# Attention weights normalised on GpSimd before they are turned, in a two-layer graph transformer

## The chip, the cores and the metric

The kernel runs on the 8 cores of one Trainium2 chip. Each core has an eighth of the batch (8 of 64 graphs) and all the weights; the cores don't talk to each other. The metric is the device time in microseconds of the slowest core. All times below are microseconds unless marked ns.

## The reference, cut to what matters

`x` is 64 graphs of 128 nodes with 256 features, `adj` one 128x128 adjacency matrix for all. Two pre-norm layers follow each other:

```python
h = relu(layernorm(x))
x = x + gat(h, W, a, beta, adj)          # one head: masked softmax over a 128x128 matrix, elu
h = relu(layernorm(x))
q, k, v = split(h @ w_qkv)               # 8 heads of 32 columns
attn = softmax(where(adj == 0, -inf, q @ k.T * scale))
o = (attn @ v) @ w_proj + b_proj
x = x + o + layernorm(o) * gamma + beta
```

The part that the change touches is the softmax of the second layer. The kernel computes `p = exp(...)` without dividing, keeps the row sums, and has to bring in 1/sum somewhere between `p` and the projection by `w_proj`.

## The kernel before

A graph is called a unit; a core has units 0 to 7, in four groups of two. Nothing loops on the chip: every engine has its program written out as a list of calls, unit by unit, in an order set by hand-written lists, and the engines meet through semaphores. A table such as `P_TURNS` gives for each step its turn on its engine, and that is the value that others wait for. The order of the calls on each of the engines is therefore the schedule, and an instruction that waits holds up all behind it on its engine. PSUM has 8 banks, and tables such as `Z_BANK`, `AV_BANK`, `PT_BANK` say which bank each step uses; many of TensorE's explicit waits only keep a bank from being overwritten too early.

First layer, for each unit: statistics (`layer_stats`, `layer_moments` on VectorE, `add_eps` and `inverse_std` on GpSimd), `centred`, a turn on TensorE (`z_turn(0, u)`), `h_copy` with ReLU on ScalarE, `gat_product` (L361), `hw_copy`, `s2_turn` (L380), `leaky`, `e0_masked`, `p0_exp`, `inverse_0`, `p0_scale` (GpSimd L1311 or ScalarE L746), `p0_turn` (L387), `p0_t_copy`, `att0` (L391), `h_exp` (L750), `elu_low` (L982), `elu_high` (L988). The result is `x1`. `keep_warm` (L491) issues products of zeros where TensorE would otherwise have nothing to do.

Second layer: statistics of `x1`, `norm` (VectorE L944 or GpSimd L1295), `z_turn(1, u)` (L355), then a split of the values in two parts, `h_high` on ScalarE and `h_low` on VectorE (L951), and of the weights (`wq_high`, `wq_low` on GpSimd L1259 or VectorE). `q_product`, `k_product` and `v_product` of a group are 12 products each (L314). Then for each unit:

- `scores` (TensorE, L441), `maxima` (VectorE, L1011: mask and row minimum, four instructions for each half unit), `p_exp` (ScalarE, L772: four exponentials for each half, with row sums),
- `p_turn` (TensorE, L449: a half of `p` is turned in four 128x128 pieces), `p_t_copy` (ScalarE L780 or VectorE L1019), `av` (TensorE, L466),
- beside that the way of the sums: `inverse` (VectorE, L1023), `inv_spread` (VectorE L1027, GpSimd L1306: each of the 8 inverse sums is written 32 times, giving 128x256), `inv_turn` (TensorE, L477, two turns), `inv_copy` (ScalarE L784, VectorE L1031), and `normalise` (VectorE, L1039: the output of `av` times the turned inverses gives `o_t`),
- `proj` (TensorE, L482 for the bias, L485 for the product), last statistics, `centre` (L1044), `residual` (L1051), then on GpSimd `add_eps` (L1271), `inverse_std` (L1284), `scale_y` (L1317), `add_residual` (L1322), and the store. For unit 7 VectorE's `result` (L1058) stands in place of the last two.

`x1_beta` (GpSimd, L1301) adds a 256-wide row to a group's 128x512 values; it is the one 128x512 step with two inputs in GpSimd's second-layer list besides `wq_low`.

Of the kernel before, what the change touches and what calls it, by code (L numbers as in the profile page):

```python
# [21 lines left out]
def turns(*order):  # L22
# [4 lines left out]
P0_POOL = turns(0, 2, 5, 6, 7)  # L27
P0_ACT = turns(1, 3, 4)
WQ_LOW_POOL = turns(0, 1)
WQ_LOW_DVE = turns(2)  # L30
V_ACT = turns(0, 1, 3)
V_DVE = turns(2)
Q_ACT = turns(0, 1, 2)
Q_DVE = turns(3)
K_ACT = turns(0, 2)
K_DVE = turns(1, 3)
P_T_ACT = turns((0, 1), (0, 0), (1, 0), (1, 1), (2, 1), (3, 1), (4, 0), (4, 1), (5, 1), (2, 0), (6, 0), (7, 1))
P_T_DVE = turns((3, 0), (5, 0), (6, 1), (7, 0))
INV_T_ACT = turns(3, 4, 2, 6, 7)
INV_T_DVE = turns(0, 1, 5)  # L40
POOL_RESULTS = turns(0, 1, 3, 4, 5, 2, 6)
DVE_RESULTS = turns(7)
INV_REP_POOL = turns(5, 6, 7)
INV_REP_DVE = turns(0, 1, 2, 3, 4)
GAT_PRODUCTS = turns(0, 1, 3, 2, 5, 4, 6, 7)
S2_TURNS = turns(0, 1, 3, 2, 5, 4, 6, 7)
P0_TURNS = turns(0, 1, 2, 3, 4, 5, 6, 7)
ATT0S = turns(0, 1, 2, 3, 4, 5, 6, 7)
Q_PRODUCTS = turns(0, 1, 2, 3)
K_PRODUCTS = turns(0, 1, 2, 3)  # L50
V_PRODUCTS = turns(0, 1, 2, 3)
SCORES = turns(0, 1, 2, 3, 4, 5, 7, 6)
P_TURNS = turns((0, 1), (0, 0), (1, 0), (1, 1), (2, 1), (3, 0), (3, 1), (4, 0), (4, 1), (5, 1), (5, 0), (2, 0), (6, 1), (6, 0), (7, 1), (7, 0))
INV_TURNS = turns(0, 1, 3, 4, 2, 5, 6, 7)
AVS = turns(0, 1, 3, 4, 5, 2, 6, 7)
PROJS = turns(0, 1, 3, 4, 5, 2, 6, 7)
HS = turns(0, 1, 3, 2, 4, 5, 6, 7)
HW_COPIES = turns(0, 1, 3, 2, 5, 4, 6, 7)
LEAKYS = turns(0, 1, 3, 2, 5, 4, 6, 7)
P0_EXPS = turns(0, 1, 3, 2, 5, 4, 6, 7)  # L60
H_EXPS = turns(0, 1, 2, 3, 4, 5, 6, 7)
WQ_HIGHS = turns(0, 1, 2)
H_HIGHS = turns(0, 1, 3, 2, 5, 4, 7, 6)
P_EXPS = turns((0, 1), (0, 0), (1, 0), (1, 1), (2, 1), (2, 0), (3, 0), (3, 1), (4, 0), (4, 1), (5, 0), (5, 1), (7, 0), (6, 1), (6, 0), (7, 1))
MASKED_E0 = turns(0, 1, 3, 2, 5, 6, 4, 7)
MAXIMA_0 = {0: 1, 1: 2, 2: 3, 3: 3, 4: 4, 5: 4, 6: 5, 7: 5}
INVERSES_0 = {0: 1, 1: 2, 2: 3, 3: 3, 4: 4, 5: 4, 6: 5, 7: 5}
P0_T_COPIES = turns(0, 1, 2, 3, 4, 5, 6, 7)
ELU_LOWS = turns(0, 1, 2, 3, 4, 5, 6, 7)
X1S = turns(0, 1, 2, 3, 4, 5, 6, 7)  # L70
H_LOWS = turns(0, 1, 3, 2, 5, 4, 7, 6)
MAXIMA = turns((0, 1), (0, 0), (1, 0), (1, 1), (2, 1), (2, 0), (3, 0), (3, 1), (4, 0), (4, 1), (5, 0), (5, 1), (7, 0), (7, 1), (6, 1), (6, 0))
INVERSES = turns(0, 1, 2, 3, 4, 5, 6, 7)
NORMALISED = turns(0, 1, 3, 4, 5, 2, 6, 7)
# [38 lines left out]

def gat_transformer(nc, x, adj, gat_w, gat_a, gat_beta, w_qkv, w_proj, b_proj, ln_gamma, ln_beta, out):
# [14 lines left out]
    with ExitStack() as ctx:  # L129
# [70 lines left out]
        sums = per_unit("sums", [P, H])  # L200
        inv_sum = per_unit("inv_sum", [P, H])
# [67 lines left out]
        def _(sp):  # L269
# [38 lines left out]
        def _(pe):  # L308
# [186 lines left out]
            w_turn()  # L495
# [936 lines left out]
```

## Time and profile before

| what | us |
|---|---|
| median of 3 runs (lowest, highest) | 80.71 (80.4, 85.29) |
| the profiled execution, its own time | 80.35 |
| span of its slowest core, first to last instruction | 78.5 |
| spans of the 8 cores | 77.4 to 78.5 |

The trace shows the slowest core of one execution. The 1.85 between its time and its span lie around the span: the start, and the end of the last store. TensorE's granted clock was 0.988 to 1.000 of full speed on the cores, 0.998 on the one shown. A matmul written once in the program is two instructions in the trace (fp32 operands), so the x of a TensorE row is twice the number of calls. Matmuls overlap: what one costs is the spacing of their starts, as the chain of waits has it, and not the mean duration of a group.

### The profile page before, as it was taken

How to read it: one execution, taken by the hardware profiler on the slowest of the kernel's cores; microseconds unless marked ns; L12 is line 12 of the kernel's file. 1: busy time of each engine (PE TensorE's matmuls, PEld its weight loads, DVE VectorE, ACT ScalarE, POOL GpSimd, SP SyncE). 2: the span in 40 equal slices, each digit the busy share in tenths (PEclk: the TensorE clock that was granted, in tenths of full speed). 3: DMA queues.
4: the chain of work that ended last, by engine and by line, in shares of the span. 5: the costliest groups of instructions: out<-in, count | busy, mean ns of one | idle time of the engine just before them, and what ended most of it. 6: DMA issues, size and time to landing. Idle time of an engine off the chain costs nothing.

```text
span 78.5 us, 2089 instructions; the slowest of 8 cores (77.4 to 78.5 us)
## 1 busy us (share of the span) xinstructions
PE 71.6 (91%) x647; PEld 57.2 (73%) x647; DVE 62.0 (79%) x301; ACT 58.2 (74%) x220; POOL 40.4 (51%) x88
## 2 busy tenths in 40 slices
PE   4989998999999998999999999999999999999600
PEld 1345876786869976989689988897978887885400
DVE  3073388688599679999879979998989998996670
ACT  0424359999996779699999999998898899942000
POOL 5249043719861996026702983032400838699850
PEclk9999999999999999999999999999999999999999
DMA  0889923400000000000000001000110010201211
GB/s 2 223 201 275 284 117 115 140 14 0 13 4 0 0 0 0 0 0 8 4 0 0 0 4 56 19 0 0 43 36 0 0 66 9 71 0 61 73 67 67
DMA packets 3525, 3.87 MB, mean 49 GB/s; under 512 B 310, under 2 KB 3258, under 8 KB 3514
## 3 DMA queue, kind: packets, MB, share of 16 engines
q1 hardware_dynamic: 2676, 3.02, 13.0%
q10 hardware_dynamic: 838, 0.72, 3.1%
q8 instruction: 5, 0.08, 0.5%
q14 instruction: 6, 0.05, 0.2%
HBM read 2.69 MB, written 1.05 MB: 48 GB/s over the span
## 4 chain that ended last, share of the span: by engine, by line
PE 63%; POOL 11%; DVE 8%; DMA 5%; ACT 5%; issue 4%; POOLq 1%
PE bank L314 17%; PE bank L361 7%; PE bank L449 6%; PE score L441 6%; PE bank L485 6%; DMA wx<-in_L_gnn_W_dram 5%; PE bank L466 4%; PE bank L391 4%; PE bank L491 3%; POOL rstd L1284 3%; PE bank L355 2%; POOL exp_h L1317 2%; ACT hw L730 2%; PE bank L477 2%; POOL exp_h L1322 2%
## 5 line engine op out<-in xcount | busy, mean ns | idle before, releaser
L772 ACT ACTIVATE p<-masked,neg_max 128x128 f32<-128x128 f32 x64 | 24.8, 393 | 1.4 <-DVE neg_max L1011 1.4
L1011 DVE CUSTOM_DVE_ANT_0 masked<-score,mask_add 128x128 f32<-128x128 f32 x64 | 14.5, 284 | 1.4 <-PE score L441 1.2
L772 ACT ACTIVATION_READ_ACCUMULATOR p<-masked,neg_max 128x1 f32 x64 | 12.2, 191 | 0.0
L1284 POOL TENSOR_TENSOR rstd<-var_eps,minus_half 128x1 f32<-128x1 f32 (+1 forms) x18 | 10.9, 608 | 0.9
L1301 POOL TENSOR_TENSOR xs<-x,lnb_m 128x512 f32<-128x512 f32 x4 | 5.1, 1279 | 10.3 <-DVE x L982 6.2
L1271 POOL TENSOR_TENSOR var_eps<-moments,eps 128x1 f32<-128x1 f32 (+1 forms) x18 | 3.7, 203 | 11.8 <-DVE moments L932 11.8
L314 PE MATMUL bank<-h_hi,wq_lo 128*128 128x256 f32 x28 | 8.4, 299 | 0.0
L485 PE MATMUL bank<-wp,inv_t 128*128 128x256 f32 x32 | 8.2, 379 | 0.0
L314 PE MATMUL bank<-h_hi,wq_hi 128*128 128x256 f32 x28 | 7.9, 281 | 0.0
L314 PE MATMUL bank<-h_lo,wq_hi 128*128 128x256 f32 x28 | 7.9, 280 | 0.0
L491 PE MATMUL bank<-warm 128*128 128x512 bf16 x15 | 6.3, 542 | 1.4 <-DVE warm L1061 1.2
L449 PE MATMUL bank<-ident,p 128*128 128x128 f32 x48 | 7.2, 277 | 0.0
L361 PE MATMUL bank<-wx,h 128*128 128x258 f32 x28 | 6.8, 380 | 0.0
L780 ACT ACTIVATE p_t<-bank 128x512 f32<-128x512 f32 x10 | 5.9, 586 | 0.4 <-PE bank L449 0.3
L449 PEld LDWEIGHTS bank<-ident,p 128*128 128x128 f32 x48 | 5.4, 140 | 1.0 <-issue 0.4
L926 DVE BATCH_NORM_STATS2 stats<-xs 128x6 f32<-128x256 f32 x8 | 3.2, 418 | 3.6 <-DMA xs<-in_x_dram 3.6
L361 PEld LDWEIGHTS bank<-wx,h 128*128 128x128 f32 x28 | 5.3, 191 | 0.8
L485 PEld LDWEIGHTS bank<-wp,inv_t 128*128 128x128 f32 x32 | 5.5, 190 | 0.4
L441 PE MATMUL score<-k,q 32*128 32x128 f32 x128 | 5.8, 296 | 0.0
L314 PEld LDWEIGHTS bank<-h_hi,wq_lo 128*128 128x128 f32 x28 | 5.3, 189 | 0.3 <-issue 0.3
L441 PEld LDWEIGHTS score<-k,q 32*128 32x128 f32 x128 | 4.3, 185 | 1.6 <-issue 1.4
L1317 POOL TENSOR_TENSOR exp_h<-exp_h,rstd 128x256 f32<-128x256 f32 x7 | 4.3, 613 | 2.2 <-DVE exp_h L1044 1.8
(126 smaller groups left out, 204.2 us busy)
## 6 DMA issues: line engine op xcount, KB each, us to landing
out_dram<-exp_h SPq DMA_DIRECT2D x7, 128.0 KB, 1.7
wq<-in_L_gnn_w_qkv_dram SPq DMA_DIRECT2D x1, 768.0 KB, 9.1
xs<-in_x_dram SPq DMA_DIRECT2D x2, 256.0 KB, 6.1
xs<-in_x_dram SPq DMA_DIRECT2D x2, 128.0 KB, 3.7
wx<-in_L_gnn_W_dram ACTq DMA_DIRECT2D x1, 256.0 KB, 4.2
xs<-in_x_dram ACTq DMA_DIRECT2D x1, 256.0 KB, 8.4
wp<-in_L_gnn_w_proj_dram SPq DMA_DIRECT2D x1, 256.0 KB, 2.8
lnb<-in_L_gnn_ln_beta_dram SPq DMA_DIRECT2D x1, 128.0 KB, 2.7
```

What stands on the lines that cost most here:

```text
L314: mm = pe.matmul(dst, lhs(i, c), rhs(j, c), start=(n == 0), stop=(n == 3 * C - 1))
L361: mm = pe.matmul(bk[HW_BANK[u]][:, first:last], h[g][:, c, b * N:(b + 1) * N], wx[:, c, first:last], start=(c == 0), stop=(c == C - 1))
L441: mm = pe.matmul(bk[j][:, c * N:(c + 1) * N], q[g][rows, c, tok], k[g][rows, c, tok], start=True, stop=True)
L449: mm = pe.transpose(dst[:, i, :], p[u % NP][:, s * HC + i, :], ident[:, :])
L485: mm = pe.matmul(dst, o_t[u][:, c * N:(c + 1) * N], wp[:, c, :], start=False, stop=(c == C - 1))
L491: pe.matmul(bk[bank][:, :], warm[:, 0:P], warm[:, :], start=True, stop=True)
L772: ins = act.activation(p[u % NP][:, at, :], masked[u % 2][:, at, :], ACT.Exp, scale=-1.0, bias=neg_max[u][:, s, j, c:c + 1], accum_out=sum ...
L780: act.activation(p_t[u % NP][:, s * HC:(s + 1) * HC, :], heads(bk[PT_BANK[u, s]])[:, :, :], ACT.Copy).then_inc(p_t_act, 1)
L1011: ins = dve.tensor_tensor_reduce(masked[u % 2][:, s * HC + j * C + c, :], src[:, j, c, :], mask_add[:, :], 1.0, HIGHEST, ALU.add, ALU.min, ...
L1284: pool.tensor_tensor(rstd[k][g][:, cols], var_eps[k][g][:, cols], minus_half[:, cols], ALU.pow).then_inc(rstd_ready[k], 1)
L1301: pool.tensor_tensor(xs[g][:, :, :], x1[g][:, :, :], lnb_m1[:, :].unsqueeze(1).broadcast_to([P, PAIR, D]), ALU.add).then_inc(x1b_ready, 1)
L1317: pool.tensor_tensor(y[u][:, :], y[u][:, :], rstd[2][g][:, b:b + 1].broadcast_to([P, D]), ALU.mult).then_inc(y_scaled, 1)
```

## The change

For units 0 to 5 the division moves. VectorE computes the inverse sums of each half as soon as that half's exponentials are there (`half_inverse`), and GpSimd multiplies the half of `p` (128x512, in place) by them (`p_norm`), so that TensorE turns weights that are already normalised. `inv_spread`, `inv_turn`, `inv_copy` and `normalise` are gone for these units, and a plain copy of `av`'s output (`o_t_copy`, ScalarE for units 1, 3, 4, 5, VectorE for 0 and 2) gives `o_t`. Units 6 and 7 keep the old way. All the orders and the banks are new.

```diff
+P_NORMED = turns((0, 0), (0, 1), (1, 1), (1, 0), (2, 1), (2, 0), (3, 0), (3, 1), (4, 0), (4, 1), (5, 1), (5, 0))
-INV_TURNS = turns(0, 1, 3, 4, 2, 5, 6, 7)
+INV_TURNS = turns(6, 7)
...
             def p_turn(u, s):
-                pe.wait_ge(p_ready, P_EXPS[u, s])
+                if (u, s) in P_NORMED:
+                    pe.wait_ge(p_normed, P_NORMED[u, s])
+                else:
+                    pe.wait_ge(p_ready, P_EXPS[u, s])
...
+            def o_t_copy(u):
+                act.wait_ge(av_done, AVS[u])
+                act.activation(o_t[u][:, :], bk[AV_BANK[u]][:, 0:C * N], ACT.Copy).then_inc(o_t_act, 1)
...
+            def half_inverse(u, s):
+
+                dve.wait_ge(p_ready, P_EXPS[u, s])
+                half = slice(s * (HC // HALF), (s + 1) * (HC // HALF))
+                dve.reciprocal(inv_sum[u][:, :].rearrange("p (c j) -> p c j", c=C)[:, :, half],
+                               sums[u][:, :].rearrange("p (c j) -> p c j", c=C)[:, :, half]).then_inc(p_inv_ready, 1)
...
+            def p_norm(u, s):
+                pool.wait_ge(p_inv_ready, P_INVERSES[u, s])
+                half = slice(s * (HC // HALF), (s + 1) * (HC // HALF))
+                inv = inv_sum[u][:, :].rearrange("p (c j) -> p j c", c=C)[:, half, :]
+                dst = p[u % NP][:, s * HC:(s + 1) * HC, :].rearrange("p (j c) n -> p j c n", c=C)
+                pool.tensor_tensor(dst, dst, inv.unsqueeze(3).broadcast_to([P, HC // HALF, C, N]), ALU.mult).then_inc(p_normed, 1)
```

Three places show how the orders move. First GpSimd's list in the second layer, around the step that adds the row to group 3 (`xs_3`, L1301 before, L1315 after). Before, it reads:

```order
L1301 TENSOR_TENSOR xs<-x_2,lnb_m 128x512
L1277 TENSOR_TENSOR neg_mean<-moments_2,minus_one 128x2
L1271 TENSOR_TENSOR var_eps_2<-moments_2,eps 128x2
L1284 TENSOR_TENSOR rstd_2<-var_eps_2,minus_half 128x2
L1295 TENSOR_SCALAR z<-x_2,neg_mean,rstd_2 128x256 x2
L1301 TENSOR_TENSOR xs<-x_3,lnb_m 128x512
L1271 TENSOR_TENSOR var_eps_0<-moments_0,eps 128x1
L1271 TENSOR_TENSOR var_eps_3<-moments_3,eps 128x2
```

After, with `p_norm` as L1323 and `norm` as L1309:

```order
L1323 TENSOR_TENSOR p0<-p0,inv_sum0 128x512
L1309 TENSOR_SCALAR z4<-x1_2,neg_mean2,rstd1_2 128x256
L1309 TENSOR_SCALAR z5<-x1_2,neg_mean2,rstd1_2 128x256
L1315 TENSOR_TENSOR xs3<-x1_3,lnb_m1 128x512
L1323 TENSOR_TENSOR p0<-p0,inv_sum0 128x512
L1323 TENSOR_TENSOR p1<-p1,inv_sum1 128x512 x2
L1323 TENSOR_TENSOR p2<-p2,inv_sum2 128x512 x2
L1315 TENSOR_TENSOR xs1<-x1_1,lnb_m1 128x512
L1323 TENSOR_TENSOR p3<-p3,inv_sum3 128x512
L1285 TENSOR_TENSOR var_eps1_3<-moments1_3,eps 128x2
```

Seven `p_norm` now stand between and around the old steps, two row additions have moved behind the first of them, and `norm` of units 6 and 7, three rows further down, comes behind the seventh.

Second, TensorE ahead of the second layer's first product. Before (`p_t` are the turned weights of the first layer, the last row is the first of `q_product(0)`):

```order
L387 MATMUL bank<-ident,p_2 128x128
L387 MATMUL score<-ident,p_3 128x128
L355 MATMUL score<-ident,z 128x128 x2
L391 MATMUL bank<-hw,p_t 128x256 x2
L314 MATMUL bank<-h_hi,wq_lo 128x256
```

After:

```order
L361 MATMUL bank4<-ident,z1 128x128 x2
L393 MATMUL bank6<-ident,p0_5 128x128
L393 MATMUL bank7<-ident,p0_4 128x128
L361 MATMUL score0<-ident,z0 128x128 x2
L397 MATMUL bank6<-hw5,p0_t5 128x256
L397 MATMUL bank7<-hw4,p0_t4 128x256
L386 MATMUL bank5<-ident,hw7 128x128
L320 MATMUL bank4<-h_hi0,wq_lo0 128x256
```

The first layer's products of units 4 and 5 (L391, now L397) and the `s2_turn` of unit 7 have moved ahead of `q_product(0)`; before they stood behind it, and `v_product(0)` stood third where it now comes after scores of three units.

Third, TensorE near the end, from the turn of unit 5's second half on. Before (L477 is `inv_turn`):

```order
L449 MATMUL bank6<-ident,p1 128x128 x4
L477 MATMUL bank5<-ident,inv_rep2 128x128 x2
L477 MATMUL bank7<-ident,inv_rep5 128x128 x2
L449 MATMUL score1<-ident,p2 128x128 x8
L466 MATMUL bank7<-p_t1,v2 32x128 x8
L466 MATMUL bank5<-p_t2,v1 32x128 x8
L482 MATMUL bank7<-bias_parts,pick 128x256
L485 MATMUL bank7<-wp,inv_t5 128x256 x2
```

After (L458 is `p_turn`, L475 `av`, L491 and L497 `proj`, L447 `scores`):

```order
L458 MATMUL bank7<-ident,p1 128x128 x4
L491 MATMUL bank6<-bias_parts,pick 128x256
L497 MATMUL bank6<-wp,inv_t4 128x256 x2
L475 MATMUL bank7<-p_t1,v2 32x128 x8
L447 MATMUL score0<-k3,q3 128x128 x2
```

The turns of the inverses are gone, and the last `scores` of the program come after `av` of unit 5, where before they stood ahead of the whole piece.

## Rows read from the trace of the kernel before

**Rows 1.** The page, busy time of each engine over the span.

```profile
PE 71.6 (91%) x647; PEld 57.2 (73%) x647; DVE 62.0 (79%) x301; ACT 58.2 (74%) x220; POOL 40.4 (51%) x88
```

**Rows 2.** Busy time by stretch: PE, PEld, DVE, ACT, POOL, clock, DMA share, GB/s.

```profile
12.76:23.12 10.36, 10.22 (x55) 7.95 (x54) 8.06 (x37) 9.92 (x33) 7.16 (x14) 1.00 0.18 54
...
29.94:65.68 35.74, 35.74 (x410) 30.86 (x413) 33.32 (x186) 33.55 (x142) 14.30 (x29) 1.00 0.04 13
65.68:76.40 10.72, 7.94 (x84) 5.88 (x75) 8.82 (x25) 4.35 (x18) 8.85 (x19) 1.00 0.15 51
```

**Rows 3.** The chain that ended last, 12.76 to 45: start, us, what.

```profile
12.76 1.74 PE bank L361 x8
...
19.11 0.34 PE bank L491
...
24.52 0.33 DVE x L988
...
30.82 2.90 PE bank L314 x24
33.72 0.66 PE score L441 x16
...
35.40 0.43 PE bank L391 x2
...
37.38 0.22 PE bank L477 x2
...
38.09 0.57 PE bank L466 x16
...
40.54 0.12 PE bank L482
40.66 0.86 PE bank L485 x4
...
43.43 0.44 PE bank L449 x4
```

**Rows 4.** The same chain, 54 to the end.

```profile
54.53 0.37 PE bank L477 x2
...
57.30 0.34 PE bank L477 x2
...
63.60 0.44 PE bank L477 x4
...
65.70 0.43 DVE inv_t L1039
...
68.97 0.40 POOL inv_rep L1306
```

**Rows 5.** GpSimd's groups by line: busy us, mean ns of one | idle before.

```profile
L1284 POOL TENSOR_TENSOR rstd<-var_eps,minus_half 128x1 f32<-128x1 f32 (+1 forms) x18 | 10.9, 608 | 0.9
L1271 POOL TENSOR_TENSOR var_eps<-moments,eps 128x1 f32<-128x1 f32 (+1 forms) x18 | 3.7, 203 | 11.8 <-DVE moments L932 11.8
L1322 POOL TENSOR_TENSOR exp_h<-exp_h,z 128x256 f32<-128x256 f32 x7 | 5.1, 731 | 0.5
L1317 POOL TENSOR_TENSOR exp_h<-exp_h,rstd 128x256 f32<-128x256 f32 x7 | 4.3, 613 | 2.2 <-DVE exp_h L1044 1.8
L1295 POOL TENSOR_SCALAR z<-x,neg_mean,rstd 128x256 f32<-128x256 f32 x4 | 2.3, 583 | 0.3
L1289 POOL TENSOR_SCALAR z<-xs,moments 128x256 f32<-128x256 f32 x1 | 1.1, 1142 | 0.0
```

**Rows 6.** GpSimd in order of time: start, us, operation, idle before.

```profile
34.78 1.28 POOL L1301 TENSOR_TENSOR xs<-x,lnb_m 128x512 f32<-128x512 f32 x1 [4.07 <-issue]
```

**Rows 7.** The tile inv_rep, VectorE's line: duration ns min/median/max, first and last start.

```profile
L1027 DVE COPY inv_rep<-inv_sum x5: 281/293/403, 35.8 to 56.9; 128x256 f32<-128x256 f32 x5
```

**Rows 8.** TensorE in order of time: the first product of `q_product(0)`.

```profile
23.12 0.36 PE L314 MATMUL bank<-h_hi,wq_lo 128*128 128x256 f32 x1
```

**Rows 9.** ScalarE in order of time: the last exponential of the program.

```profile
67.70 0.39 ACT L772 ACTIVATE p<-masked,neg_max 128x128 f32<-128x128 f32 x1
```

More of the change, by code:

```diff
@@ L549, in _ @@
+            pe.wait_ge(leaky_ready, LEAKYS[4])
+            att0(2)
+            gat_product(7)
+            z_turn(1, 1)
+            pe.wait_ge(x1_ready, X1S[3])
+            p0_turn(5)
+            pe.wait_ge(x1_ready, X1S[2])
+            p0_turn(4)
+            z_turn(1, 0)
+            att0(5)
+            att0(4)
+            s2_turn(7)
             wait_wq(0)
@@ new lines, in _ @@
+            pe.wait_ge(max_ready, MAXIMA[1, 0])
+            scores(2)
+            pe.wait_ge(v_dve, V_DVE[1])
+            z_turn(1, 5)
+            v_product(0)
+            pe.wait_ge(p_t_act, P_T_ACT[0, 0])
+            p_turn(0, 1)
+            pe.wait_ge(max_ready, MAXIMA[2, 0])
+            scores(3)
+            wait_h1(2)
+            q_product(2)
+            pe.wait_ge(p_t_dve, P_T_DVE[0, 1])
+            p_turn(1, 0)
+            k_product(2)
+            pe.wait_ge(q_act, Q_ACT[2])
@@ L599, in _ @@
+            z_turn(1, 7)
             pe.wait_ge(pool_const, 2)
@@ L1125, in _ @@
[L1125 to L1130 removed]
+            e0_masked(7)
+            elu_low(5)
+            negate_max_0(6, 7)
+            elu_low(4)
+            elu_high(5)
+            elu_high(4)
+            inverse_0(6, 7)
+            norm(3)
+            q_copy(0)
+            p0_t_copy(7)
+            layer_stats(1, 5)
+            p0_t_copy(6)
+            h_low(2)
@@ L1146, in _ @@
-            maxima(1, 0)
-            inverse(0)
-            layer_stats(1, 5)
-            inv_spread(0)
-            p0_t_copy(7)
-            layer_moments(1, 4, 5)
-            maxima(1, 1)
-            elu_low(6)
-            inv_copy(0)
-            elu_high(6)
-            normalise(0)
-            layer_stats(1, 6)
-            maxima(2, 1)
-            h_low(5)
-            h_low(4)
-            elu_low(7)
+            elu_low(7)
+            elu_low(6)
+            elu_high(7)
+            half_inverse(0, 0)
@@ new lines, in _ @@
+            elu_high(6)
+            q_copy(1)
+            maxima(1, 1)
+            maxima(1, 0)
+            v_copy(1)
+            half_inverse(0, 1)
+            layer_stats(1, 6)
+            half_inverse(1, 1)
+            maxima(2, 1)
+            maxima(2, 0)
+            h_low(4)
+            h_low(5)
+            half_inverse(1, 0)
+            p_t_copy(0, 1)
+            maxima(3, 1)
+            half_inverse(2, 1)
+            maxima(3, 0)
+            v_copy(0)
+            half_inverse(2, 0)
@@ L1162, in _ @@
+            p_t_copy(1, 0)
+            layer_stats(1, 7)
+            k_copy(2)
+            p_t_copy(2, 1)
+            half_inverse(3, 0)
+            layer_moments(1, 6, 7)
+            v_copy(2)
+            half_inverse(3, 1)
+            maxima(4, 1)
+            maxima(4, 0)
+            o_t_copy(0)
+            bias_low()
+            maxima(5, 1)
+            half_inverse(4, 0)
+            h_low(6)
+            h_low(7)
+            residual(0)
             layer_stats(2, 0)
-            elu_high(7)
@@ L1164, in _ @@
             layer_moments(2, 0)
-            layer_stats(1, 7)
-            maxima(2, 0)
-            inverse(1)
-            layer_moments(1, 6, 7)
-            inv_spread(1)
-            dve.wait_ge(ln_loaded, 32)
-            centre(0)
-            residual(0)
-            inv_copy(1)
-            norm(6)
-            maxima(3, 0)
-            h_low(7)
-            inverse(2)
-            maxima(3, 1)
-            v_copy(2)
-            normalise(1)
-            h_low(6)
-            maxima(4, 0)
```

746 lines of the change are left out of this document (355 added, 391 removed).

## The prediction

> **What bounds the kernel now.** I read the busy shares first. TensorE is busy 91% of the span, VectorE 79%, ScalarE 74%, GpSimd 51% [rows 1]. So TensorE is the first suspect and GpSimd has room, but an average over stages says little. The windows by stage say more [rows 2]. From 29.94 to 65.68 TensorE is busy in all 35.74 us; ScalarE (33.55) and VectorE (33.32) are close behind, and GpSimd works 14.30. In that stretch a step taken off TensorE is worth what it costs, as long as nobody else is made to take 2 us more. Before it, 12.76 to 23.12, every engine has holes and the time is made by chains from one engine to the next. After 65.68 TensorE is busy 7.94 of 10.72: there the ends of the units wait for each other. The clock is at its upper level in these three windows (1.00 of full speed, 2.4 GHz), so it plays no part now.
>
> The chain of waits gives the prices on TensorE as spacings of starts [rows 3]: a q, k or v product 1.42 to 1.45 (2.90 for two), scores 0.66, `p_turn` 0.44, `av` 0.57, `proj` 0.98 (0.12 and 0.86), one `att0` 0.43, a first-layer product 0.87 (1.74 for two), one keep-warm product 0.34. A single fp32 turn is 0.11 (`inv_turn` has two in 0.22), `z_turn` is 0.22.
>
> **The change part by part, on TensorE.** Six `inv_turn` go. They are five pieces of the chain: two of 0.22 (one is shown [rows 3]), then 0.37, 0.34 and 0.44 for units 2 and 5 together [rows 4]. Sum 1.59, all of it in the stretch where TensorE never rests: **-1.6**. The longer pieces hold small gaps around the turn; pure issue would be 6 x 0.22 = 1.3.
>
> **The front.** The orders before `q_product(0)` are new and this costs. Before, that product starts at 23.12 [rows 8]. After, from `gat_product` of unit 2 on (it starts near 12.75 by my count, as the pair at 12.76 does now) stand 6 first-layer products (5.2), 6 `z_turn` (1.3), 6 single turns of scores sums (0.66), 6 `p0_turn` (0.66), 6 `att0` (2.6) and 2 keep-warm products (0.7): 11.1, so 23.9 at the earliest. Before, the same stretch had 4 `att0`, 4 `p0_turn`, 5 `s2_turn`; thus 2 x 0.43 + 2 x 0.11 + 0.11 = 1.19 was only moved forward, and is no loss. But the last links are on VectorE. I followed the lists: `att0` of units 0 and 1 ends near 18.1, `att0(3)` near 21.4, its exponential near 21.8; then VectorE has in a row two `elu_low`, an inverse, two `elu_high`, two statistics, two `p0_t_copy` and two `h_low` ahead of `q_product(0)`. At 0.33 for a 128x256 step [rows 3], 0.2 for a copy, 0.15 for the inverse and 0.3 of waiting for ScalarE that is 8 x 0.33 + 0.4 + 0.15 + 0.3 = 3.5: 25.3, and the product at 25.5. That is 2.4 later than now, of which 1.19 comes back: **+1.2**. Bounds: 0 (23.9, only TensorE's own work) and +2.5 (each of the three links that I took as free, GpSimd's `norm`, ScalarE's `h_high`, the `p0_exp` of unit 5, adds 0.4).
>
> **The middle.** Between `scores(0)` and `k_product(1)` TensorE now also does first-layer work, with holes: about 2.2 us for about 1.4 of work, ahead of the 30.82 of [rows 3]. After, all of that is ahead of `scores(0)` and I find 0.4 of hole: **-0.4**. In the stretch itself VectorE gets 4 more copies of q, k, v and 2 more of `p_t` (0.6 each) and loses 5 `inv_spread` to 1 (0.29 each [rows 7]), 2 `inv_copy`, 4 of 8 `normalise` and 3 of 4 `norm`: nearly even. ScalarE loses three q, k, v copies net, two of `p_t` and 4 of 5 `inv_copy`, and gets 4 `o_t_copy`: 2.4 less, hidden under TensorE. Inverses by halves are 12 short steps for 6.
>
> **GpSimd** gets 12 `p_norm`. Neither such an operation nor a busy GpSimd in this stretch is in the trace. Nearest is `x1_beta`: 128x512, two inputs, one of them repeated, 1.28 [rows 6]. From the 128x256 steps, the one with a repeated factor takes 0.613 and the plain one 0.731 [rows 5]; in that ratio `p_norm` would be 1.07. The upper end is 2.6: `centred` on GpSimd took 1.142 where `norm`, the same size and kind, took 0.583 on the mean [rows 5], twice as long. I take 1.28, as size, inputs and form are `x1_beta`'s. From `p_norm(0, 0)` to the end of `p_norm(5, 0)` GpSimd then has 12 x 1.28 = 15.4, two `x1_beta` 2.6, four `norm` 2.3 (0.58), one `scale_y` 0.6, three `inverse_std` at 0.608 and four sums of 128x1 or 128x2 at 0.203 [rows 5]: 23.5. `scores(0)` starts near 30.4; four `maxima` and the exponentials of the half follow, so `p_norm(0, 0)` starts near 33.7 and the last ends at 57.2 if it never waits. TensorE reaches `p_turn(5, 0)` 28.6 after 30.4 (9 products, 7 scores, 11 `p_turn`, 4 `av`, 3 `proj`, 4 `z_turn`, from the prices above), at 59.0. So the queue has some 2 to spare at its end, but it is 90% full, and on the way several arrivals are within 0.3 of the moment TensorE wants them: `p_turn(0, 1)`, `(1, 0)`, `(3, 0)`, and the `z_turn` of unit 6, whose `norm` is queued behind seven `p_norm`. I put **+0.2** for these. Behind each waiting `p_turn` stands the whole of TensorE.
>
> A page of the Trainium skill speaks against loading GpSimd, and here the row comes first: VectorE's copy beside the 1.28 step at 34.78 [rows 6] is the one at 35.8 that took 0.403 where the others took 0.281 to 0.293 [rows 7], a delay of 0.12. By the Trainium skill (SBUF — State Buffer, "Who interferes with whom") GpSimd and VectorE share a port pair, and the instruction that issues second waits for the whole of the first, if VectorE's has two inputs in SBUF or is a fast copy. By that rule the few such steps that fall beside a `p_norm` (`bias_low` is one) could each stand up to 1.28, and the sum would be some 0.5 to 1 higher; by the row it stays as it is. Most of VectorE's steps there read PSUM.
>
> **The tail.** Now `normalise(5)` holds TensorE for 0.43 and its hand-overs [rows 4]; `o_t_copy(5)` comes long before its `proj`. The spreading of unit 7's sums waits in GpSimd's queue until 68.97 and takes 0.40 [rows 4]; it moves to VectorE (0.29 [rows 7]) with nothing ahead of it. And after the last exponential, which ends near 68.1 [rows 9], one `p_turn` less (0.44) is left. Some of these overlap: **-0.9**.
>
> **Sum:** -1.6 + 1.2 - 0.4 + 0.2 - 0.9 = -1.5. From the profiled 80.35 that is 78.85, say **78.9**. The median of the runs shown is 80.71, 0.4% above the profiled execution, so a run of the changed kernel may as well show 79.2. A difference under 2%, 1.6 us, is about what a measurement of this kernel can't tell from none.
>
> **The rivals.**
> - *The front is not late.* If `q_product(0)` starts near 24.2, with TensorE's own work as its bound, the +1.2 goes: 80.35 - 2.7 = 77.6. For it: the moved work is paid anyway. Against: six steps with hand-overs between five engines that must all be on time.
> - *No gain.* The front costs its upper end, +2.5 in place of +1.2, or the zero-slack arrivals cost 0.2 each time in place of once: 80.2. For it: ScalarE is busy 9.92 of 10.36 in the front window [rows 2] and gets three `p0_scale` more there.
> - *GpSimd becomes the bound* (the slower side). The place is its queue from `p_norm(0, 0)` to `p_norm(5, 0)`. Its slack is about 2.0 and the gain to eat is 1.5, so with 12 steps the change turns to a loss from 1.28 + 3.5 / 12 = 1.57 a step, and to over 2% slower from 1.57 + 1.6 / 12 = 1.70. At 1.9, within the bounds above, it is 12 x 0.62 - 2.0 = 5.4 more: 84.3. For it: a four-dimensional form that no row shows. Against: all seven repeated-factor steps took 0.613, and one 128x512 step 1.28 beside a busy VectorE.
>
> **How the numbers follow.** My forecast gets 0.48, the front that is not late 0.22, no gain 0.18, GpSimd as bound 0.12. The forecast lies just on the bound of 2% (78.7 by the profiled execution, 79.1 by the median), so I give 0.47 of it to faster: 0.48 x 0.47 + 0.22 = 0.45 faster, 0.12 slower, the rest 0.43 the same. The range leaves out the worst of GpSimd's case and the best of the first rival: 77.2 to 81.1.
>
> **What would show it.** In the changed profile: 4 `inv_turn` rows in place of 16 matmul instructions; `p_norm` as 12 rows of 1.2 to 1.35; `q_product(0)` near 25.5; TensorE busy without holes from about 31 to 62; the last exponential near 67.5. Wrong is the front if that product starts below 24.5 or above 26.5; wrong is GpSimd's cover if TensorE's idle time before `p_turn` ends in `p_norm` for over 0.5 in all; the whole prediction is wrong if `p_norm` takes 1.57 or more, or if the clock falls from its upper level in the holes of the front, of which this trace has no instance.

## The result, and the profile after

The changed kernel takes 80.19 us (median of 9 runs) where the kernel before took 82.11 us beside it; the ratio is **0.9951, 95% interval 0.993 to 0.9971**. The medians lie further apart because some runs of the kernel before were disturbed, and the ratio leaves those out. It is 0.5% faster, no change by the bound of 2%. The forecast was 78.9 us, 1.8% faster. The profiled execution took 79.97 us with a span of 78.2 us, 0.38 us less than before's 80.35.

The page of the changed kernel, busy time of each engine over the span, and its granted clock in 40 slices:

```profile
PE 71.1 (91%) x637; PEld 56.7 (73%) x637; DVE 62.9 (81%) x299; ACT 55.9 (71%) x217; POOL 53.8 (69%) x99
...
PEclk9999999999999999999999999999999999999975
```

GpSimd went from 40.4 to 53.8 us busy [rows 1], ScalarE lost 2.3, TensorE only 0.5. The same three stretches as in [rows 2], bounded by the same events (start:end, length, then busy time of PE, PEld, DVE, ACT, POOL, clock, DMA share, GB/s):

```profile
12.76:25.67 12.91, 12.01 (x62) 9.05 (x62) 10.85 (x51) 12.35 (x43) 8.86 (x18) 1.00 0.21 43
31.18:60.86 29.68, 29.68 (x342) 26.47 (x342) 28.18 (x158) 25.18 (x112) 24.20 (x33) 1.00 0.02 7
60.86:75.99 15.13, 12.35 (x137) 9.37 (x136) 12.81 (x52) 9.03 (x39) 11.38 (x23) 0.97 0.16 54
```

The 0.97 of the last stretch costs nothing: the granted clock is 1.00 up to TensorE's last end at 73.90 and falls behind it (mean 0.64 from there on).

`q_product(0)` starts at 25.67, where it was 23.12 [rows 8]. From there TensorE hardly rests: one window from that product to its last end shows it, and the same window of the kernel before:

```profile
25.67:73.90 48.23, 47.54 (x526) 40.57 (x526) 44.30 (x223) 38.95 (x165) 38.36 (x60) 1.00 0.05 18
```

```profile
23.12:74.27 51.15, 50.22 (x546) 42.67 (x545) 45.94 (x236) 43.16 (x176) 26.28 (x50) 1.00 0.05 17
```

Of 48.23 us TensorE is busy 47.54. Of the 0.69 of rest, 0.55 is one hole near the very end. That is the hole ahead of the last `proj`, at 72.65; the row with a wait before it is a whole stretch away, in the front, at 23.61 (TensorE in order of time: start, us, operation, idle before and what ended it):

```profile
23.61 0.59 PE L393 MATMUL bank<-ident,p 128*128 128x128 f32 x2 [0.71 <-ACT p L750]
...
72.65 0.39 PE L491 MATMUL bank<-bias_parts,pick 128*128 128x256 f32 x1 [0.55 <-DVE inv_t L1055]
```

One caution: in this view a matmul of q, k or v lasts 0.28 us while the next starts 0.12 us behind it, so a short delay hides under such an overlap, wholly or in part, and doesn't count as rest. Two such delays come up under e4.

The window from the first gapless moment to TensorE's last end turned out to be the key view, and it was there before the prediction too: [rows 2] gave the last stretch 7.94 busy of 10.72 and I read hand-overs into the difference, though 2.1 of the 2.8 us lie behind TensorE's last end and 0.55 in that one hole.

The chain of waits of the changed kernel tells another story about 60.9 to 68.4 (start, us, what):

```profile
60.94 0.59 ACT p_t L784
...
66.89 1.55 ACT p L776 x8
```

By it ScalarE's last exponentials set the end, and ScalarE's one long hole seems to be to blame:

```profile
59.89 0.39 ACT L788 ACTIVATE inv_t<-bank 128x256 f32<-128x256 f32 x1 [2.73 <-PE bank L475]
```

That gave **theory T**, with which the experiments began: the tail is bound by ScalarE, which idles in its queue at `o_t_copy(4)`, so relief of TensorE can't reach the end. **Rival R1**: TensorE is the bound up to the end, and the front's lateness alone ate the gain. **Rival R2**: waits for `p_norm` ate it.

The new work, GpSimd's rows by line; the twelve `p_norm` start between 34.4 and 57.5:

```profile
L1323 POOL TENSOR_TENSOR p<-p,inv_sum 128x512 f32<-128x512 f32 x12 | 12.6, 1050 | 4.1 <-DVE inv_sum L1030 4.1
L1315 POOL TENSOR_TENSOR xs<-x,lnb_m 128x512 f32<-128x512 f32 x4 | 5.1, 1283 | 0.0
```

### The profile page after: what moved, and what is told of

Read it like the earlier page. It is cut to its first block, busy times and chain, and to the rows that moved or that the text cites. A ratio compares the mean times of both kernels' runs of the same rounds, so it can differ in the third digit from the quotient of the medians.

```text
span 78.2 us, 2070 instructions; the slowest of 8 cores (77.2 to 78.2 us)
## 1 busy us (share of the span) xinstructions
PE 71.1 (91%) x637; PEld 56.7 (73%) x637; DVE 62.9 (81%) x299; ACT 55.9 (71%) x217; POOL 53.8 (69%) x99
## 3 DMA queue, kind: packets, MB, share of 16 engines
HBM read 2.69 MB, written 1.05 MB: 48 GB/s over the span
## 4 chain that ended last, share of the span: by engine, by line
PE 72%; ACT 13%; DVE 4%; issue 3%; POOL 3%; POOLq 1%; ACTq 0%
PE bank L320 21%; PE bank L503 8%; ACT p L776 7%; PE bank L458 7%; PE score L447 6%; PE bank L367 6%; PE bank L497 4%; PE bank L397 4%; PE bank L361 4%; PE bank L475 3%; ACT p L744 2%; PE bank L338 1%; ACT p_t L784 1%; PE bank L491 1%; PE bank L386 1%
## 5 line engine op out<-in xcount | busy, mean ns | idle before, releaser
L1323 POOL TENSOR_TENSOR p<-p,inv_sum 128x512 f32<-128x512 f32 x12 | 12.6, 1050 | 4.1 <-DVE inv_sum L1030 4.1
L1285 POOL TENSOR_TENSOR var_eps<-moments,eps 128x1 f32<-128x1 f32 (+1 forms) x18 | 4.2, 231 | 9.3 <-DVE moments L937 8.9
L320 PE MATMUL bank<-h_hi,wq_lo 128*128 128x256 f32 x32 | 9.6, 301 | 0.1
L320 PE MATMUL bank<-h_lo,wq_hi 128*128 128x256 f32 x32 | 9.0, 281 | 0.0
L320 PE MATMUL bank<-h_hi,wq_hi 128*128 128x256 f32 x32 | 9.0, 281 | 0.0
L458 PE MATMUL bank<-ident,p 128*128 128x128 f32 x60 | 8.4, 274 | 0.0
L497 PE MATMUL bank<-wp,inv_t 128*128 128x256 f32 x32 | 8.2, 379 | 0.0
L458 PEld LDWEIGHTS bank<-ident,p 128*128 128x128 f32 x60 | 6.8, 141 | 0.5 <-issue 0.2
L320 PEld LDWEIGHTS bank<-h_hi,wq_lo 128*128 128x128 f32 x32 | 6.0, 189 | 0.7 <-issue 0.5
L320 PEld LDWEIGHTS bank<-h_lo,wq_hi 128*128 128x128 f32 x32 | 6.1, 190 | 0.0
L320 PEld LDWEIGHTS bank<-h_hi,wq_hi 128*128 128x128 f32 x32 | 6.1, 189 | 0.0
L447 PE MATMUL score<-k,q 32*128 32x128 f32 x128 | 5.8, 296 | 0.0
L497 PEld LDWEIGHTS bank<-wp,inv_t 128*128 128x128 f32 x32 | 5.5, 190 | 0.4
L447 PEld LDWEIGHTS score<-k,q 32*128 32x128 f32 x128 | 4.3, 185 | 1.6 <-issue 1.0
```

The costliest lines, as they stand in the source:

```text
L320: mm = pe.matmul(dst, lhs(i, c), rhs(j, c), start=(n == 0), stop=(n == 3 * C - 1))
L447: mm = pe.matmul(bk[j][:, c * N:(c + 1) * N], q[g][rows, c, tok], k[g][rows, c, tok], start=True, stop=True)
L497: mm = pe.matmul(dst, o_t[u][:, c * N:(c + 1) * N], wp[:, c, :], start=False, stop=(c == C - 1))
L1285: pool.tensor_tensor(var_eps[k][g][:, cols], moments[k][g][:, cols, 1], eps[:, cols], ALU.add).then_inc(eps_added[k], 1)
L1323: pool.tensor_tensor(dst, dst, inv.unsqueeze(3).broadcast_to([P, HC // HALF, C, N]), ALU.mult).then_inc(p_normed, 1)
```

## The experiments

Each run is compared with runs of the kernel before on the same chip. Two numbers more come from each profile, read from the time lines of all eight cores: the mean start of `q_product(0)`, and the mean time from there to the end of the last result (**rest**). In one kernel the rest differs between cores by at most 0.16 us (f3, b3 and b4, with their falls of the clock or waits, apart), while `q_product(0)` differs by about 1 us in the changed kernel, and already its first `gat_product` does (8.66 to 9.62). So the rest shows 0.1 us where the ratios show 0.3%. The profiles of e2, s1, s1b, s2 and b4 have cores whose `q_product(0)` is 1.5 to 4 us late; the rest is free of that.

| run | ratio (95%) | q_product(0) | rest |
|---|---|---|---|
| before | 1 | 22.63 | 53.24 |
| changed | 0.9951 (0.993 to 0.9971) | 25.32 | 50.29 |
| a0, changed again | 0.9951 (0.9923 to 0.998) | 25.18 | 50.27 |
| e1 | 0.9987 (0.9963 to 1.0011) | 25.51 | 50.28 |
| e2 | 0.9997 (0.9969 to 1.0024) | 25.99 | 50.39 |
| e3 | 0.9932 (0.9902 to 0.9962) | 25.05 | 50.17 |
| e4 | 0.9874 (0.9843 to 0.9905) | 25.36 | 49.81 |
| e5 | 1.0032 (1.0011 to 1.0054) | 25.33 | 51.06 |
| e6 | 1.0089 (1.0052 to 1.0126) | 25.40 | 51.39 |
| b1 | 0.9961 (0.9936 to 0.9986) | 22.59 | 53.09 |
| b2 | 0.9951 (0.9924 to 0.9978) | 22.67 | 52.71 |
| a1 | 1.0137 (1.0088 to 1.0186) | 25.25 | 51.91 |
| b3 | 1.1599 (1.1546 to 1.1653) | 22.41 | 65.87 |
| b4 | 1.0962 (1.0807 to 1.1116) | 23.81 | 60.67 |
| f3 | 1.0309 (1.0258 to 1.036) | 24.76 | 53.33 |
| g1 | 1.0147 (1.0102 to 1.0192) | 25.14 | 51.91 |
| s1 | 0.988 (0.9827 to 0.9934) | 25.40 | 50.26 |
| s1b | 0.9944 (0.9913 to 0.9974) | 25.19 | 50.26 |
| s2 | 1.0169 (1.0063 to 1.0275) | 25.41 | 50.26 |
| c1 | 0.9897 (0.9868 to 0.9925) | 25.09 | 50.28 |

### Who sets the tail: e3, b1, a1

e3 (and b1, the same in the kernel before):

```
 def p_exp(u, s):
+    if (u, s) == (6, 1):   # one 128x32 and one 128x4 exponential, then return
```

> The changed kernel with the exponentials of the half (6, 1) cut from four of 128x128 with sums (some 1.55 us of ScalarE) to one of 128x32 and one of 128x4 (some 0.35 us); this half of unit 6 is not computed. Theory T (from scores(6) on, the last four halves of exponentials on ScalarE are the chain that sets the end): the last exponential ends about 1.2 us earlier than 68.33 and the time falls by 0.9 to 1.2 us, ratio 0.980 to 0.984. Rival R1 (TensorE is the bound up to the end, and the front's lateness alone ate the gain): TensorE's work is unchanged and the time falls by less than 0.3 us, ratio 0.991 or above.

> The kernel before with the exponentials of the half (6, 1) cut in the same way (some 1.55 us of ScalarE to some 0.35 us; this half is not computed). If the end of the kernel before is set by ScalarE's last exponentials as well (theory T, by which the relief of TensorE never could reach the end alone): the time falls by 0.7 to 1.2 us, ratio 0.985 to 0.991. If TensorE's total sets the end of before (rival R1): ratio 0.996 to 1.000.

1.2 us off ScalarE's last stretch shorten the rest by 0.12 in the changed kernel and by 0.15 in the one before. Theory T asked for 0.9 to 1.2 and falls; the chain of waits named ScalarE because an exponential was the last arrival, while TensorE had other work all that time. a1 asks the same of TensorE:

```
 def av(u):
+    if u < 6:
+        for c in range(C):
+            pe.transpose(bk[AV_BANK[u]][:, c * N:(c + 1) * N], ident[:, :], ident[:, :])
```

> The changed kernel with the six inv_turn put back as dummies: two transposes of the identity ahead of each av of units 0 to 5, into the bank that av writes next, with no wait and no reader; in the kernel before these six took 1.59 us. Rival R1 (TensorE is gapless from q_product(0) to its last product, so each piece of its work counts in full): +1.3 to +1.6 us on the changed kernel, ratio 1.011 to 1.015. Theory T in what is left of it (part of TensorE's work lies in the shade of ScalarE's last exponentials): +0.2 to +0.9 us, ratio 0.998 to 1.006.

Rest +1.62, time +1.5 us (1.0137 less 0.9951). R1 holds: behind `q_product(0)` TensorE's work counts in full, the six removed turns among it.

### Orders at the tail: e5, e6

> The changed kernel with scores(6) put earlier in TensorE's order (q_product(3) ahead of p_turn(4,0), scores(6) ahead of proj(3)) and q_copy(3) moved ahead of p_t_copy(4,0) on VectorE; no work is added or taken away. Theory T (the place of the last group's scores in TensorE's order, and not TensorE's total, decides when the last exponentials begin): scores(6) begins 0.7 to 1.2 us before 58.52, the hole of 2.73 us on ScalarE shrinks, the last exponential ends 0.3 to 0.9 us earlier, ratio 0.984 to 0.991. Rival R1 (TensorE is the bound up to the end): ratio unchanged, 0.994 to 0.996. Rival O (ScalarE's order, in which o_t_copy(4) and two p_t copies stand ahead of p_exp(6,1), holds the exponentials whatever scores(6) does): scores(6) earlier, but p_exp(6,1) still at 61.2 to 61.4 and no gain.

> The changed kernel with p_exp(6,1) ahead of p_t_copy(5,1) and p_t_copy(5,0) in ScalarE's order. Theory T: p_exp(6,1) begins at about 60.3 in place of 61.41, the copies come 1.6 us later, and the sum of ScalarE's work behind its hole is unchanged (it is idle 0.17 us less), so the last exponential moves by under 0.3 us; av(5) comes later: ratio 0.992 to 0.998. Rival O (the two copies ahead of p_exp(6,1) are what makes the last exponentials late): the last exponential ends 0.7 to 1.1 us earlier, ratio 0.983 to 0.988.

Both missed: no work was added, and both are slower, by 0.8 and 1.1 us of rest, which no branch had. Rival O of e5 comes nearest: `scores(6)` came 32.4 us behind `q_product(0)` where it had been 32.85, and nothing was gained. Each run opened a hole on the engine that has none to spare; in e5 TensorE waits for `q_copy(3)` (0.35), and ScalarE's hole grew to 3.47. In e6 `av(5)` waits for the copies that now stand behind the exponentials (TensorE in order of time):

```profile
63.40 0.65 PE L475 MATMUL bank<-p_t,v 128*32 128x128 f32 x16 [1.16 <-ACT p_t L784]
```

### What the mechanism costs: e4, g1, b2, b3, b4

e4 leaves out `p_norm` and `half_inverse`; TensorE's turns wait for `p_ready`.

> The changed kernel without the twelve products of p by the inverse sums on GpSimd and without the twelve half inverses on VectorE; the attention of units 0 to 5 stays unnormalised, and TensorE's turns of p wait for the exponentials directly. Theory T (the way over GpSimd costs TensorE nearly nothing): the time falls by at most 0.2 us, ratio 0.993 to 0.996. Rival R2 (p_norm's waits or its shared port with VectorE ate the gain): the time falls by 0.5 us or more, ratio 0.989 or below, and TensorE is ahead by as much at 60.9.

The rest shrinks by 0.48 us, the ratio by 0.8%: more than theory T's 0.2 and R2's size, but not R2's place, since at 60.9 TensorE is ahead by 0.16 and not by 0.5. From `q_product(0)` on both kernels have the same 526 matmuls in the same order, so their starts can be laid side by side. In the mean over the eight cores they part at two matmuls only, by 0.15 and by 0.34, and both are the first of a `proj`. No turn of p starts later behind its `p_norm` than without it, so R2's first half, waits for `p_norm`, falls.

The first place is `proj(0)`, which needs VectorE's `bias_low`, a 1x256 step. In the changed kernel that step stands beside GpSimd's `p_norm(3, 1)` of 49.03 to 50.08; then the same place in e4 (L491 and L488 are the first product of `proj(0)`):

```profile
49.26 1.10 DVE L917 TENSOR_TENSOR bias_parts<-bias_rows,bias_parts 1x256 fp32r<-1x256 f32 x1
50.16 0.44 PE L361 MATMUL bank<-ident,z 128*128 128x128 f32 x2
50.50 0.36 PE L491 MATMUL bank<-bias_parts,pick 128*128 128x256 f32 x1
```

```profile
49.24 0.41 DVE L914 TENSOR_TENSOR bias_parts<-bias_rows,bias_parts 1x256 fp32r<-1x256 f32 x1
50.14 0.44 PE L361 MATMUL bank<-ident,z 128*128 128x128 f32 x2
50.33 0.36 PE L488 MATMUL bank<-bias_parts,pick 128*128 128x256 f32 x1
```

`bias_low` stands 0.69 us longer and ends 0.28 after `p_norm`'s end, and on all eight cores `proj(0)` starts 0.15 behind it (0.67 in e4, where something else releases it). By the Trainium skill (SBUF — State Buffer, "Who interferes with whom") the second of the pair waits for the whole of the first; this trace agrees, and the row of 0.12 by which I went had been a copy, not such a step. In a1 and g1 `bias_low` falls otherwise, takes 0.87 and 0.60, and TensorE has 0.16 back at this place.

The second place is `proj(6)`, at 70.28. It needs VectorE's `normalise(6)`, ahead of which VectorE stands still for 0.25 in the changed kernel and not in e4:

```profile
69.80 0.42 DVE L1055 TENSOR_TENSOR inv_t<-bank,inv_t 128x256 f32<-128x256 f32 x1 [0.25 <-issue]
```

```profile
69.30 0.41 DVE L1052 TENSOR_TENSOR inv_t<-bank,inv_t 128x256 f32<-128x256 f32 x1
```

The profile shows nothing that VectorE waits for there, and the last `p_norm` ended 11 us earlier. The 0.25 to 0.27 stands on every core of every run that has the new orders together with `p_norm`, and neither in e4 nor in the kernel before. It comes and goes with the mechanism in these orders; why is open.

g1 puts a dummy product of 128x256 ahead of each `p_norm`:

> The changed kernel with a dummy product of 128x256 (about 0.61 us) ahead of each of the twelve p_norm on GpSimd, 7.3 us more in its queue, and nothing else. By the prediction's rival on GpSimd (slack of about 2.0 us, the rest on the path): the time grows by 12 x 0.61 - 2.0 - 2.8 (the difference of 1.28 to 1.05, twelve times) = 2.5 us, ratio about 1.026. If the slack was gone already (theory P: p_norm holds TensorE by 0.5 us as it is): +4 to +7 us, ratio 1.045 to 1.08. If GpSimd's waits absorb it (it waited 4.1 us for the inverse sums): under +1 us, ratio under 1.008.

7.3 us more in the queue lengthen the rest by 1.62 only, so 5.7 us of slack were there at 1.05 us a step, 2.9 at the 1.28 of the forecast. GpSimd's wait for the inverse sums (4.1) took up most of them. The result lies between the branches (2.5 and under 1): GpSimd is not the bound, and the rival that made it so was priced too high by about 0.9.

b2 is the kernel before without the inverses of units 0 to 5 (six `inv_turn` gone, six copies in place of the products), in the old orders:

> The kernel before, in its own orders, without the inverse, spread, turn and copy of units 0 to 5 (six inv_turn, 1.59 us of TensorE, and six plain copies in place of the products with the turned inverses); the attention of units 0 to 5 stays unnormalised. This is all that the change can take away, without new orders. Theory T (the tail's ScalarE chain hangs on the scores of group 3, which move earlier by the inv_turns ahead of them): 5 of the 6 inv_turns stand ahead or beside them, the time falls by 0.8 to 1.3 us, ratio 0.984 to 0.990. Rival R1 (TensorE's total alone): 1.5 us, ratio 0.981. Rival N (the removed turns were hidden and give nothing): ratio 0.997 to 1.000.

The inverse turns give back 1.45 us of TensorE, but the rest falls by only 0.53, less than both T and R1 said and more than N. About half of the lost 0.9 stands at the turns of p, which follow right behind their exponentials in these orders (one shows as a wait, 0.26). b3 adds the mechanism to these orders, b4 moves it to better places on GpSimd:

> The kernel before in its own orders, with the change's mechanism alone: half inverses on VectorE, twelve products of p by them on GpSimd, each behind the step that ends next after its exponentials, and no turned inverses of units 0 to 5. Without these products the same orders gave 0.9951. Theory P (a product on GpSimd holds TensorE's turns of p by some 0.5 us in all, as the changed kernel without them showed): ratio 0.999 to 1.006. Rival Q (the waits that the products bring lie where TensorE waited for p anyway): ratio 0.994 to 0.997, and the new orders are what the change lost by. Rival G (in orders that were not made for them GpSimd's 12.6 us collide with its own due steps): ratio above 1.012.

> b3_old_orders (1.1599) with the products on GpSimd and one half inverse at better places: p_norm(0,0) ahead of x1_beta(2), p_norm(1,0) ahead of norm(5), x1_beta(3) behind p_norm(2,1), p_norm(2,0) behind add_residual(0), p_norm(4,0) ahead of inverse_std(2,1), half_inverse(0,1) ahead of k_copy(1); TensorE's, ScalarE's orders are still those of the kernel before. Theory P (in the old order TensorE takes each turn of p right behind its exponentials, so that each stands 1.2 us or more longer, whatever GpSimd's order): ratio 1.03 to 1.12. Rival G (only the order of GpSimd and VectorE was to blame): ratio 0.998 to 1.01.

16% and 10% slower than the kernel before. In b3 a part of that is the clock: around a hole of 2.5 us the granted clock falls, to 0.50 from 40 to 44 us on seven of the eight cores. b4 has it at 1.00 from 22 to 60 us on seven cores, so it shows the mechanism alone: the rest is 7.4 us longer, and six waits for `p_norm` make 6.8 of it. The longest two:

```profile
36.10 0.63 PE L455 MATMUL bank<-ident,p 128*128 128x128 f32 x4 [1.67 <-POOL p L1311]
40.12 0.63 PE L455 MATMUL score<-ident,p 128*128 128x128 f32 x4 [1.42 <-POOL p L1311]
```

Of b3's branches only rival G had the right side, and b4 speaks against it: with GpSimd's order mended the loss is still 10%, in theory P's range of 1.03 to 1.12, though four of the six waits are shorter than P's 1.2 us. The new orders are a condition of the change: they put other work of TensorE between the exponentials and the turn. So the front that they made late is its price, and the question is which part of it was needed.

### The front: e1, e2, f3, s1, s2, c1

e2 adds `keep_warm(4, 3)` ahead of `q_product(0)`:

> The changed kernel with three dummy transposes group (some 0.64 us of TensorE work) ahead of q_product(0), so that the front is later by that much and nothing else differs. Theory T and rival R1 (the front's lateness passes one to one to the end): +0.5 to +0.7 us on the changed kernel, ratio 1.001 to 1.004. Rival S (there is slack behind the front, so that its +1.36 us was not what ate the gain): under +0.2 us, ratio up to 0.9975.

On most cores the stretch from the first `gat_product` to `q_product(0)` grows from 16.05 to 16.50 us, 0.2 of the dummies falling into a hole, and the time grows by 0.37 us (0.46%), which the intervals give to some 0.3 only. It lies between the two branches; one to one fits best, but no run shows it closer.

> The changed kernel (ratio 0.9951 to before) with one ScalarE step of its front, wq_high(1) of 0.63 us, moved from ahead of exp_h(3) to behind p0_scale(4). Theory T (the front is bound by ScalarE's queue, busy 12.35 of 12.91 us there, and what the front gains passes through a gapless TensorE to scores(6) and so to the end): q_product(0) begins 0.3 to 0.6 us earlier than 25.67, and the time falls by 0.2 to 0.5 us, ratio 0.989 to 0.993. Rival F (the front's length is not ScalarE's): q_product(0) within 0.15 us of 25.67 and the ratio stays 0.995. Rival K (k_product(0), which needs wq_lo(1), comes late instead): q_product(0) earlier, but a hole of about 0.5 us ahead of k_product(0), ratio 0.995 or above.

`q_product(0)` came no earlier: `wq_high(1)` had filled a hole in which ScalarE waits for TensorE's `att0(3)`, and behind `p0_scale(4)` it delayed `h_high(0)`. It came 0.19 later in the mean, and the ratio is 0.0036 higher: rival F comes nearest, theory T falls. f3 reorders four engines at the end of the front:

```
+z_turn(1, 0)
 p0_turn(5)
 p0_turn(4)
-z_turn(1, 0)
-att0(5), att0(4), s2_turn(7)
 q_product(0)
+att0(5), att0(4), s2_turn(7)
```

> The changed kernel with the end of its front in another order: z_turn(1,0) ahead of p0_turn(5), q_product(0) ahead of att0(5), att0(4) and s2_turn(7), h_high(0) directly behind h_high(1) on ScalarE, and h_low(1), h_low(0) ahead of p0_t_copy(5) on VectorE; no work is added or taken away. Theory F (the front is late because q_product(0) stands behind two att0 whose p0 comes late, so TensorE waits where it could compute): q_product(0) begins 0.6 to 1.0 us earlier, 1.0 us of att0 work moves behind it, TensorE's holes ahead of 25.67 shrink by 0.2 to 0.7 us and the end comes as much earlier, ratio 0.987 to 0.993. Rival H (the late att0 only moves the hole behind q_product(0), to p0_turn(7) or k_product(0)): ratio 0.994 to 0.998.

`q_product(0)` is 0.56 us earlier and the end 2.5 us later. Ahead of the product stand holes of 0.85 and 0.81 us in place of one of 0.71. Behind it stand two that the changed kernel does not have, 0.71 ahead of `k_product(0)` and 0.52 ahead of a turn of the first layer: rival H's place, at a price that it did not have. On two of the eight cores the granted clock falls as well. Cores 6 and 1, 4 us each (columns as in the windows above):

```profile
26.00:30.00 4.00, 3.57 (x15) 2.69 (x14) 0.52 (x5) 0.99 (x4) 1.60 (x4) 0.57 0.00 0
```

```profile
26.00:30.00 4.00, 2.82 (x19) 2.21 (x17) 2.25 (x10) 3.08 (x11) 1.16 (x3) 1.00 0.00 0
```

On core 1 the rest grew by 2.7 to 52.95: 1.0 of that is the work that moved behind the product, and most of the remainder are the two new holes. On core 6 it is 54.30, 1.3 more with the lower clock. Neither case of the expectation had the clock. The next three looked at the dummies:

```
 a_turn()
-keep_warm(4, 2)
+keep_warm(4, 1)
...
-keep_warm(5, 2)
+keep_warm(5, 1)
```

> The changed kernel with two of its nine dummy products of TensorE's front dropped (keep_warm(4,2) and keep_warm(5,2) to one each), which leaves the four that the kernel before has ahead of its first gat_product. Theory D (TensorE is gapless from its first turn of w on, so that the two dummies more, 0.22 us each, are a part of the front's lateness): the first gat_product begins 0.4 us earlier, and the end comes 0.3 to 0.45 us earlier, ratio 0.989 to 0.992. Rival L (the front waits for its loads, and the dummies fill holes): ratio 0.994 to 0.996.

> s1_two_dummies_less once more, since its first interval was wide (0.983 to 0.993), beside the changed kernel on the same chip. Theory D: ratio 0.004 to 0.006 below that of the changed kernel beside it. Rival L: within 0.002 of it.

> The changed kernel as it is, beside the next run on the same chip. Its ratio should be the first measurement's, 0.993 to 0.997; its profiled cores give q_product(0) at 25.3 us in the mean and 50.3 us from there to the end.

The first `gat_product` starts at 8.75 us in the mean in s1b, 9.00 in a0. But in the mean the stretch to `q_product(0)` grew by the same 0.26, most of it on two cores: by a wait of 0.34 for a first-layer z on one and by a stretch at the lower clock on another. The time is the same (0.9944 beside 0.9951, s1's first 0.988 not repeated). Theory D had the place right and the gain wrong.

s2 drops all six dummies ahead of the first `gat_product`:

> The changed kernel without the six dummies between w_turn and the first gat_product (1.3 us of TensorE). Theory D: the front shortens until a load or a VectorE or ScalarE step takes the dummies' place, between 0.4 and 1.3 us, ratio 0.979 to 0.990. Rival L: ratio 0.994 to 0.996. Rival W (the dummies hold TensorE's granted clock, and without them it falls to the lower of its two levels for a stretch): the granted clock shows below 9 tenths in slices ahead of 25 us, and the ratio is above 0.996.

The product starts near 8.2, and around that moment the clock falls to its lower level on four of the eight cores. Core 2, a window of 2 us:

```profile
10.00:12.00 2.00, 2.00 (x7) 1.52 (x6) 1.73 (x7) 0.48 (x1) 1.23 (x3) 0.50 0.39 157
```

The first eight matmuls of `gat_product` take 3.60 us there (8.78 to 12.38), 1.75 in the changed kernel. Rival W holds, 1.0169.

> s1_two_dummies_less with two steps swapped as well: on ScalarE p0_exp(5) ahead of h_exp(2), on VectorE inverse_0(4,5) ahead of elu_low(2), so that p0_scale(5), for which TensorE waits 0.71 us at 22.9, comes earlier. Theory F (that hole passes one to one to the end): the hole shrinks to about 0.45 us, q_product(0) comes 0.2 to 0.3 us earlier than in s1, ratio 0.003 below that of s1 (0.986 to 0.989). Rival H (another wait takes its place): the same ratio as s1 within 0.002.

Rival H: the hole before `p0_turn(5)` is still 0.78 us, ended now by VectorE's x in place of ScalarE's p. The 0.9897 itself lies below the changed kernel's interval, but it was measured beside s1's 0.988, of which 0.9944 was left when s1 was run again; c1 was not run again, and its q_product(0) and rest are within 0.23 us of the changed kernel's. So no version tried is shown to beat the changed kernel, except e4, which leaves work out.

## Why the prediction was wrong

Forecast and measurement differ by 1.1 us, and the failing step is **the tail** (-0.9 forecast, near +0.2 measured). The terms, measured from core to core (25.67 and 75.99 against 23.12 and 76.37):

- **-1.6 for six `inv_turn`: right.** a1 puts them back for +1.5 to +1.6.
- **Front +1.2: right, slightly small.** 25.67 - 23.12 = 2.55 against 2.4, of which the 1.19 of moved work came back: +1.36 (means of the cores: 2.69, +1.5). The links named were partly others: two keep-warm products more ahead of the first `gat_product`, and 0.71 of waiting for `p0_scale(5)`. e1, f3, s1 and c1 show that undoing one of them brings another wait or the lower clock. What would shorten it all stays open.
- **Middle -0.4: right.** Before, TensorE goes from a `z_turn`, which costs 0.22, to the next `att0` in 0.65, and that loss of 0.43 has no counterpart in the changed kernel:

```profile
29.29 0.38 PE L355 MATMUL bank<-ident,z 128*128 128x128 f32 x2
29.94 0.70 PE L391 MATMUL bank<-hw,p_t 128*128 128x256 f32 x2 [0.28 <-DVE p_t L976]
```

- **GpSimd +0.2: nearly the size, by luck.** I counted late turns of p, and none is late. What costs 0.15 is `bias_low` beside a `p_norm`, the case that I had weighed and put at nothing. A `p_norm` took 1.05, not 1.28.
- **Tail -0.9: this failed, it came out near +0.2.** I took the hold at `normalise(5)`, the spread of unit 7 and the shorter path behind the last exponential as gains of 0.9. The first gave 0.15: two `av` in a row take 1.19 ahead of `proj(5)` before (64.99 to 66.18) and 1.04 in the changed kernel (48.09 to 49.13). The other two gave nothing, because TensorE has other work all that time and its one hole there, 0.55 ahead of the last `proj`, is in both kernels; the turn behind the last exponential is among its work in both. e3 and b1 show it: 1.2 us off ScalarE's path gave 0.12 and 0.15. And `normalise(6)` brought a new delay of 0.34 that I had no term for; by e4 it goes with the mechanism, and counted there it leaves -0.15 for the tail. The last exponential ends at 68.3, not 67.5, and it doesn't matter.

The rest shrank by 2.95 in the mean of the cores. The pieces are -1.59, -1.19 of moved work, -0.43, -0.15, +0.15 and +0.34, together -2.87; 0.08 is left over. In the forecast's terms: -1.6 + 1.36 - 0.43 + 0.15 + 0.19 = -0.3, where -0.38 was measured and -1.5 forecast, and the tail is 1.1 of the difference. R1 was right on the tail; R2 had the size of half a microsecond and not its cause; theory T fell. Of the prediction's rivals "no gain" came nearest (80.2), but for a cause it did not name: neither the front at its upper end nor late turns of p. By the rule of the Trainium skill (SBUF — State Buffer, "Who interferes with whom") that I weighed and did not go by, the sum would have been 79.4 to 79.9, nearer to the 79.97 measured. Its mechanism is real here, but that nearness is luck too, since it explains 0.15 of the 1.1.

## What to carry to other kernels

Before pricing a term, look at the bounding engine alone from its first gapless moment to its last end. Where its idle time there was under 2%, as in both kernels here, a "shorter path" on another engine gave next to nothing, however the chain of waits coloured it. But a busy share of 98% does not prove that nothing holds the engine: 0.48 us of delay showed as no wait in any row of TensorE, and only the starts laid beside those of a run without the mechanism showed its two places. Normalising on an idle engine ahead of the matmul is cheap only if the order of the bounding engine puts other work between the producer and the turn; the same mechanism in the old order cost 10 to 16%, in the latter with a fall of the clock. A mean over the cores of "start of the bound stretch" and "rest" resolves 0.1 us where run times give 0.3%.

## What the runs showed of the hardware

- GpSimd's product with an inverse repeated along the innermost axis took 1.05 us for 128x512, and one with the operand repeated in the middle 1.283 (rows above); a 128x256 step with a repeated factor 0.613, a plain one 0.728.
- A one-partition step of VectorE with two SBUF inputs takes 0.41 us alone and 1.10 beside a GpSimd product of 1.05, and ended 0.28 after it.
- The granted clock fell to 0.50 of full speed in the front on four of eight cores when six dummy products were dropped (s2), and in b3 around a hole of 2.5 us. In f3 it fell on two cores (mean 0.57 over 4 us on one) behind two holes of 0.8 us, while six cores with the same two holes stayed at 1.00, as the changed kernel did behind its single hole of 0.71. In b4 it stayed at 1.00 on seven cores with holes of up to 1.7.
